# A token shift by an address offset, LayerNorm rows on ScalarE and new issue orders in a two-layer local-attention kernel

## What was changed

Norms, shift, gates, taps and the issue orders.

- The rows of both LayerNorms ahead of the layers are normed by ScalarE (scale and bias of an activation) and no longer by GpSimd; GpSimd makes the bias, mean times reciprocal deviation.
- The shift DMAs ahead of `tin` are gone. The unshifted block is transposed, and the copies that leave PSUM write the upper 64 channels one column further right into a buffer that holds a whole sequence. So `hi` and `lo` are two instructions each, of 64 partitions.
- The sigmoid of the gates waits for its own parameters alone; the mask `choose` has a semaphore of its own.
- The taps are multiplied and copied in two halves. The second multiply of a spectral product alone waits for the negated spectrum.
- All issue orders are new. TensorE's has 13 warmups ahead of its first other step (17 before), `fwda0` ahead of `taps0`, and 70 warmups in all (69 before).

```diff
 SP_ORDER = """
-shift_in0 shift_in1 shift_v0 shift_in2 shift_in3 load_next1 shift_v1 shift_in4 shift_v2 shift_in5 mlp_in0 shift_v3
...
+load_next1 shift_v0 shift_v1 shift_v2 mlp_in0 shift_v3 shift_v4 mlp_in1 shift_v5 shift_v6 mlp_in2 shift_v7 shift_v8
...
+mlp_in7 store6 store7
 """
 PE_ORDER = """
-warmup0 warmup1 warmup2 warmup3 warmup4 warmup5 warmup6 warmup7 warmup8 warmup9 warmup10 warmup11 warmup12 warmup13
-warmup14 warmup15 warmup16 taps0 warmup17 tspec0 fwda0 warmup18 warmup19 warmup20 tspec1 backa0 warmup21 warmup22
-warmup23 warmup24 warmup25 warmup26 warmup27 warmup28 fwdb0 tin0 warmup29 warmup30 warmup31 qproj0 kproj0 tbias0
-warmup32 tin1 fwda1 backb0 warmup33 warmup34 kproj1 tq0 qproj1 vproj0 tk0 warmup35 score0 backa1 fwdb1 tpo0 tin2 tpe0
-warmup36 warmup37 vale0 valo0 vproj1 tk1 kproj2 tq1 qproj2 tin3 score1 vproj2 backb1 warmup38 tpo1 tpe1 tout0 valo1
...
-tpe15 mt6 tout14 tpo15 vale15 valo15 wout14 tout15 upc6 wout15 upa6 upb6 warmup58 warmup59 warmup60 warmup61 down6
-warmup62 warmup63 warmup64 warmup65 mt7 warmup66 upc7 upb7 upa7 warmup67 warmup68 down7
+warmup0 warmup1 warmup2 warmup3 warmup4 warmup5 warmup6 warmup7 warmup8 warmup9 warmup10 warmup11 warmup12 fwda0 taps0
+warmup13 warmup14 tspec0 warmup15 warmup16 warmup17 tspec1 backa0 warmup18 warmup19 warmup20 warmup21 warmup22
+warmup23 warmup24 warmup25 warmup26 warmup27 tin0 fwdb0 warmup28 kproj0 qproj0 tbias0 warmup29 tin1 fwda1 warmup30
+warmup31 warmup32 backb0 tk0 kproj1 qproj1 vproj0 tq0 warmup33 warmup34 score0 fwdb1 backa1 tpe0 tpo0 tin2 warmup35
+vale0 valo0 vproj1 tin3 tk1 kproj2 qproj2 tq1 warmup36 warmup37 score1 backb1 tpo1 vproj2 tpe1 warmup38 valo1 vale1
...
+valo14 mt6 tpe15 tout14 tpo15 vale15 valo15 wout14 tout15 upb6 wout15 upa6 upc6 warmup59 warmup60 warmup61 down6
+warmup62 warmup63 warmup64 warmup65 warmup66 mt7 warmup67 warmup68 upc7 upa7 upb7 warmup69 down7
 """
 ACT_ORDER = """
-gates0 ctaps0 negown0 wqkvhi0 negnext0 hi0 sqq0 sqk0 hi1 sqk1 cq0 sqq1 ck0 cv0 expe0 expo0 cpo0 cpe0 wonehi0 hi2 ck1
...
+gates0 ynorm0 ctaps0 ctaps1 negown0 wqkvhi0 ynorm1 negnext0 wonehi0 znorm0 hi0 ynorm2 sqk0 sqq0 hi1 ck0 sqk1 sqq1 cq0
...
 """
 DVE_ORDER = """
-init0 params0 grow0 grow1 grow2 grow3 grow4 grow5 init1 factors0 scatter0 scatter1 ystat0 own0 cmula0 wqkvlo0 cadda0
...
+init0 params0 ystat0 factors0 scatter0 grow0 grow1 grow2 grow3 grow4 scatter1 grow5 own0 cmula0 init1 cadda0 ystat1
...
 """
 POOL_ORDER = """
-init0 pads0 pads1 power1 power2 power3 power4 power5 power6 power7 power8 pads2 pads3 yrs0 ynorm0 yrs1 ynorm1 zrs0
...
+init0 power1 power2 power3 pads0 power4 pads1 pads2 power5 power6 power7 yrs0 power8 pads3 yrs1 zrs0 carried0 yrs2
...
 """
-
-
-def shift_parts(b):
-    return len(RUNS) + (1 if b else 0)
...
-        x3 = sb("x3", [P, NBLK, 3, DH])
-        x = x3[:, :, 1::-1, :]
+        x = sb("x", [P, NBLK, D])[:, :, :].rearrange("p r (a d) -> p r a d", a=2)
         y = x
         xa3 = sb("xa3", [P, NBLK, 3, DH])
         xa = xa3[:, :, 1::-1, :]
-        x_shifted = x3[:, :, 1:3, :].rearrange("p r a d -> p r (a d)")
         xa_shifted = xa3[:, :, 1:3, :].rearrange("p r a d -> p r (a d)")
-        hT = sb("hT", [P, 2, 2, P], F32R)
+        hT = sb("hT", [P, 2, 1 + LEN], F32R)
         sq = sb("sq", [P, 2 * INNER])
         spread = sq[:, :].rearrange("p (u g a c) -> p u g a c", u=2, g=GROUPS, a=TAPS)
         ss = sb("ss", [P, 2, 2 * HEADS])
...
         def halves(row):
             return row.rearrange("p (a d) -> p a d", a=2)
 
@@ -319,7 +318,7 @@
 
             sp.dma_start(par[:, :, :], T["par"]).then_inc(par_in, 16)
             load_x(0)
-            sp.dma_start(choose[:, :], T["choose"]).then_inc(par_in, 16)
...
-            def shift_in(m):
-                l, r, b = place(m)
-                if l == 0:
-                    need(sp, ln_done[1], r + 1)
-                else:
-                    need(sp, mlp_added, r // CB + 1)
-                need(sp, ht_mm, m - BLKS + 1)
-                if m == 0:
-                    sp.wait_ge(pad_done, N_PAD)
...
+                need(pe, taps_copied, 2 * issued["taps"])
                 need(pe, qt_copied, issued["tq"])
                 need(pe, even_copied, issued["tpe"])
                 need(pe, hidb_done, issued["upb"])
@@ -449,10 +434,10 @@
             def taps(s):
                 t_low_free()
                 pe.wait_ge(grown, DOUBLINGS + 1)
-                pe.wait_ge(spread_done, 2)
                 pe.wait_ge(ident_in, 16 * 2)
-                for g in range(GROUPS):
-                    for u in range(2):
+                for u in range(2):
+                    pe.wait_ge(spread_done, u + 1)
+                    for g in range(GROUPS):
                         nc.tensor.matmul(p_t[u * HALFSPAN:(u + 1) * HALFSPAN, g * TAPS * CHANNELS:(g + 1) * TAPS * CHANNELS],
                                          waves[:, g, 0:HALFSPAN], spread[:, u, g, :, :].rearrange("p a c -> p (a c)"),
                                          start=(g == 0), stop=True, skip_group_check=True)
@@ -462,7 +447,7 @@
...
-                need(pe, taps_copied, 1)
+                need(pe, taps_copied, c + 1)
...
             def tin(m):
                 l, r, b = place(m)
-                need(pe, xs_in[b], 16 * shift_parts(b) * (m // BLKS + 1))
+                if l == 0:
+                    need(pe, ln_done[1], r + 1)
+                else:
+                    need(pe, mlp_added, r // CB + 1)
                 small_free()
-                nc.tensor.transpose(p_in, x_shifted[:, r, :], ident[:, :]).then_inc(ht_mm, 1)
+                nc.tensor.transpose(p_in, x[:, r].rearrange("p a d -> p (a d)"), ident[:, :]).then_inc(ht_mm, 1)
 
             def project(m, part, out):
                 l = m // NBLK
                 need(pe, ht_copied, m + 1)
+                if m == 0:
+                    pe.wait_ge(pad_done, N_PAD)
                 if m % NBLK == 0:
                     pe.wait_ge(w_lo[3 * l + part], 1)
-                return split_product(out, lambda k: hT[:, m % 2, k, :],
+                return split_product(out, lambda k: hT[:, k, m % BLKS * P:(m % BLKS + 1) * P],
...
-                act.wait_ge(par_in, 16 * 2)
+                act.wait_ge(par_in, 16)
                 nc.scalar.activation(par[:, 0:2, :], par[:, 0:2, :], ACT.Sigmoid).then_inc(gate_done, 1)
...
+            def pair_norm(i, k):
+                need(act, ln_bias[k], i + 1)
+                for n in range(CB):
+                    r = i * CB + n
+                    nc.scalar.activation(x[:, r], halves(x1[:, r, :]), ACT.Identity, bias=ln_nm[:, i, k, n:n + 1],
+                                         scale=ln_rs[:, i, k, n:n + 1]).then_inc(ln_done[k], 1)
+
+            def ynorm(i):
+                pair_norm(i, 0)
+
+            def znorm(i):
+                pair_norm(i, 1)
+
             def ctaps(s):
                 need(act, taps_mm, 1)
-                nc.scalar.activation(tapsT[:, :, :].rearrange("p a (g c) -> p a g c", g=GROUPS),
-                                     p_t[:, 0:512].rearrange("p (g a c) -> p a g c", g=GROUPS, a=TAPS), ACT.Copy).then_inc(taps_copied, 1)
+                nc.scalar.activation(tapsT[:, 2 * s:2 * s + 2, :].rearrange("p a (g c) -> p a g c", g=GROUPS),
+                                     p_t[:, 0:512].rearrange("p (g a c) -> p a g c", g=GROUPS, a=TAPS)[:, 2 * s:2 * s + 2],
+                                     ACT.Copy).then_inc(taps_copied, 1)
...
             def hi(m):
                 need(act, ht_mm, m + 1)
-                need(act, q_mm, m - 1)
-                need(act, k_mm, m - 1)
-                need(act, v_mm, m - 1)
-                nc.scalar.activation(hT[:, m % 2, 0, :], p_in, ACT.Copy).then_inc(ht_hi, 1)
+                free = m - BLKS + (2 if m % BLKS < BLKS - 1 else 1)
+                need(act, q_mm, free)
+                need(act, k_mm, free)
+                need(act, v_mm, free)
+                nc.scalar.activation(kept(0, m), p_in[0:DH], ACT.Copy).then_inc(ht_hi, 1)
+                nc.scalar.activation(moved(0, m), p_in[DH:D], ACT.Copy).then_inc(ht_hi, 1)
...
+                    nc.vector.memset(hT[DH:D, :, 0:1].bitcast(F32), 0.0).then_inc(pad_done, 1)
...
                 need(dve, coef_done, 3)
-                dve.wait_ge(par_in, 16 * 2)
+                dve.wait_ge(choose_in, 16)
...
-            def multiply(kernel, at):
+            def multiply(kernel, at, negated):
 
                 tokens = p_v[:, :].rearrange("p (i n) -> p i n", i=2)
                 nc.vector.tensor_tensor(products[:, at, :].rearrange("p (i n) -> p i n", i=2), tokens,
                                         spectra[:, kernel, 0:1, :].broadcast_to([P, 2, SPAN]), ALU.mult)
+                need(dve, negated, 1)
...
             def lo(m):
-                need(dve, ht_hi, m + 1)
-                nc.vector.tensor_tensor(hT[:, m % 2, 1, :], p_in, hT[:, m % 2, 0, :].bitcast(F32),
-                                        ALU.subtract).then_inc(ht_copied, 1)
```

(103 more changed lines are left out.)

21 lines of the change are left out of this document (4 added, 17 removed).

## What the kernel has to compute

```python
x = x + attn_ref(layernorm(x), delta, alpha, beta, gamma, omega)   # a long convolution along the tokens, by FFT
x = x + ffn_ref(layernorm(x), wqkv, q_scale, k_scale, wo, ln_g, ln_b, w1, b1, w2, b2)

def shift_token(t):                      # second half of the channels comes from the token before
    t1, t2 = jnp.split(t, 2, axis=-1)
    t2 = jnp.pad(t2, ((0, 0), (1, 0), (0, 0)))[:, :-1]
    return jnp.concatenate([t1, t2], axis=-1)

def _layer(x, wqkv, qs, ksc, wo, lg, lb, w1, b1, w2, b2):      # twice
    q, k, v = jnp.split(shift_token(x) @ wqkv, 3, axis=-1)     # 8 heads of 64
    q, k = rotary_xpos(l2norm(q) * qs, l2norm(k) * ksc)
    x = x + local_attention(q, k, v) @ wo                      # windows of 64, look back one window
    h = layernorm(shift_token(x)) * lg + lb
    a, g = jnp.split(h @ w1 + b1, 2, axis=-1)
    return x + (a * gelu(g)) @ w2 + b2
```

## Where the time went without the edit

| what | us |
|---|---|
| median of 3 runs | 258.68 (258.66 to 259.58) |
| the profiled execution's own time | 258.45 |
| its span on the slowest core (core 6) | 256.3 |
| its spans on all cores | 237.5 to 256.3 |
| busy on core 6: PE, DVE, ACT, POOL | 248.1, 161.1, 147.4, 168.6 |
| share of TensorE (PE) in the chain that ended last | 94% |

### One profiled run, no edit

The page is one execution under the profiler, slowest core; times in us unless marked ns, Lnnn a source line. Parts: engine busy times, 40 slices in busy tenths (PEclk is TensorE's granted clock), DMA queues, the critical chain, the costliest instruction groups (busy, mean ns, idle before and its releaser), DMA issues.

```text
span 256.3 us, 6781 instructions; the slowest of 8 cores (237.5 to 256.3 us)
## 1 busy us (share of the span) xinstructions
PE 248.1 (97%) x2340; PEld 193.9 (76%) x2340; DVE 161.1 (63%) x377; ACT 147.4 (57%) x330; POOL 168.6 (66%) x164
## 2 busy tenths in 40 slices
...
DMA packets 13705, 11.42 MB, mean 45 GB/s; under 512 B 6845, under 2 KB 10858, under 8 KB 13674
## 3 DMA queue, kind: packets, MB, share of 16 engines
...
HBM read 5.70 MB, written 0.52 MB: 24 GB/s over the span
## 4 chain that ended last, share of the span: by engine, by line
PE 94%; DMA 1%; ACT 1%; DVE 1%; issue 1%; SPq 0%; POOL 0%; DVEq 0%; POOLq 0%
PE p_s L446 14%; PE p_qk L399 10%; PE p_v L399 8%; PE p_qk L617 7%; PE p_small L645 7%; PE p_s L592 6%; PE p_t L399 5%; PE p_small L689 5%; PE p_v L482 4%; PE p_small L499 3%; PE p_v L636 3%; PE p_t L560 3%; PE p_t L601 3%; PE p_t L567 3%; PE p_t L608 3%; PE p_s L581 2%
## 5 line engine op out<-in xcount | busy, mean ns | idle before, releaser
L1226 POOL TENSOR_TENSOR rn<-ss,minus_half 128x16 f32<-128x16 f32 x16 | 46.6, 2910 | 7.4 <-DVE ss L1033 6.3
L446 PE MATMUL p_s<-minus_half 128*16 128x256 f32 x138 | 40.8, 432 | 0.9 <-POOL minus_half L1134 0.9
L781 ACT ACTIVATE pS<-p_s,nmax 128x128 f32<-128x128 f32 x128 | 35.6, 387 | 9.2 <-DVE nmax L1037 9.2
L1209 POOL TENSOR_TENSOR qk<-t,rn 128x512 f32<-128x512 f32 x32 | 33.6, 1069 | 1.2 <-POOL rn L1226 1.0
L399 PE MATMUL p_qk<-wqkv,hT 128*128 128x512 f32 x96 | 30.1, 442 | 0.0
L1037 DVE TENSOR_REDUCE nmax<-p_s 128x4 f32<-128x512 f32 x32 | 21.0, 687 | 14.5 <-PE p_s L592 14.5
L1199 POOL TENSOR_TENSOR t<-t 128x512 f32<-128x512 f32 x16 | 20.5, 1279 | 13.6 <-DVE t L1007 13.6
L1204 POOL TENSOR_TENSOR t<-t 128x512 f32<-128x512 f32 x16 | 20.4, 1275 | 10.9 <-DVE t L1007 10.9
L1003 DVE TENSOR_TENSOR t<-p_qk,tab 128x512 f32<-128x512 f32 x32 | 21.9, 686 | 6.4 <-ACT sq L748 3.5
L446 PEld LDWEIGHTS p_s<-minus_half 128*16 128x16 f32 x138 | 12.0, 103 | 18.4 <-issue 11.1
L617 PE MATMUL p_qk<-Vs,pT 128*64 128x65 f32 x256 | 21.1, 238 | 2.8 <-DMA Vs<-V 2.4
...
## 6 DMA issues: line engine op xcount, KB each, us to landing
...
```

The costliest lines, as they stand in the source:

```text
L446: nc.tensor.matmul(p_s[0:2 * HEADS, 512:512 + 2 * P], minus_half[:, :], minus_half[:, 0:1].broadcast_to([P, 2 * P]), start=True, stop=True)
L781: last = nc.scalar.activation(pS[:, m % 2, j, :], p_s[:, j * P:(j + 1) * P], ACT.Exp, bias=nmax[:, m % 2, j:j + 1])
L1209: return nc.gpsimd.tensor_tensor(qk[:, m % 2, cols].rearrange("p (h d) -> p h d", d=DH), t1[:, m % 2, cols].rearrange("p (h d) -> p h d", ...
L1226: nc.gpsimd.tensor_tensor(rn[:, m % 2, :], ss[:, m % 2, :], minus_half[:, :], ALU.pow).then_inc(rn_done, 1)
```

## A guess before measuring

TensorE's work at its clock was taken as the bound. Slowest undisturbed core 239.8 us, less 0.5 for shorter waits, plus 2.15 from span to time, made 241.5 us; range 239.5 to 258.8 us.

## Timing with the edit

The edit saved 6.0% of the run time.

| what | before | after |
|---|---|---|
| median, us (10 runs each, one chip) | 258.53 (257.42 to 259.58) | 243.03 (242.18 to 245.28) |
| ratio after to before | | 0.9403, 95% interval 0.9361 to 0.9445 |
| spans of the cores in the profiled run | 237.5 to 256.3 | 239.3 to 240.8 |
| busy on the slowest core: PE, DVE, ACT, POOL | 248.1, 161.1, 147.4, 168.6 | 229.6, 167.2, 156.4, 161.5 |

What follows compares the result with a forecast made beforehand.

Steps and rivals of the forecast that it cites:

- The step that decided: TensorE on cores 6 and 7: whether they still lose their clock; all cores staying near 1.00 held somewhat likelier than not.
- the slowest undisturbed core: Slowest of cores 2 to 5, which kept their clock at 0.986 or more: 239.8 us, the base of the sum.
- the new order parts the dense groups: TensorE's head: one dense group goes ahead of the taps, warmups stand between the others; all cores then likely near 1.00.
- The small term: TensorE's chain: 0.5 us saved by shorter waits, since the time from fewer early warmups comes back later.
- The shift DMAs: DMA queue: what the change removes there, as from DVE and POOL, was said to lie off the slowest core's chain.
- Four warmups fewer at the head: TensorE ahead of the taps: about 1.7 us less, given back since the list has one warmup more in all.
- 0.21 us for a light record: TensorE's warmups: eight records of 0.21 us each, giving about 1.7 us for four warmups.
- eight norms for ScalarE: ScalarE: gets eight norms and sixteen more short copies, yet stays far from full.
- the strongest way to slower: TensorE's denser head brings the clock's fall at 10 us rather than 20, some 50 us more of it: about 262 us.
- the 2.15 us: Whole kernel: 2.15 us added to go from a core's span to the measured time.
- The rival: TensorE's clock grant falls again wherever work is dense: about 258.2 us, chance about 4 in 10.

## Review

### Why the prediction was right, and where its steps missed

**The main cause.** The kernel became faster because TensorE no longer loses its clock, and it keeps the clock because of where one group of matmuls stands in its list. Before, the spectra of the taps and the first forward transform ran side by side (2.05 and 1.79 us), 1.4 us of warmups followed, then two more dense groups; at about 20 us the granted clock of two cores fell from 1.00 to 0.81 (between the engine's half and full speed) and was back only at about 178 us, and those cores needed 256.3 us where others needed 237.5 to 239.8. After the change all cores of the profiled run have a mean clock of 0.98 or more and need 239.3 to 240.8 us. With TensorE's list alone set back to the old grouping, in the kernel after, the time was 261.18 us, and in all of 9 runs four or six cores lost their clock (means of 0.87 to 0.88), while two kernels with the transform ahead of the taps lost it in none of 10 runs on the same chip. With the transform alone moved ahead of the taps, in the kernel before, it was 244.8 us and no loss in 9 runs, on a chip where the kernel before lost the clock in 9 of 12 runs and had a median of 258.12 us.

**The step that decided, right.** The prediction said that the gain is the clock of two cores and little else, took the slowest undisturbed core (239.8 us), and forecast 241.5 us with 239.5 to 258.8 as its range. Measured were 243.03 us, and a gain of 15.5 us against the forecast 17.2 us. That the clock would be kept it held only somewhat likelier than not, and its range took in both outcomes (241.5 and 258.2 us), so this half of it was a bet that came out.

**Why the clock is kept, right in direction, too broad in its words.** It said that the new order parts the dense groups. In both profiles with a loss, four dense groups stood within 9.7 us, as two pairs with 1.4 us of light matmuls between. With the transform moved ahead of the taps only three are left in that stretch, and none of the 30 runs with such an order lost the clock. The warmups between those three aren't what keeps it: run without them, the kernel after had two dense groups side by side for 3.84 us, then 1.32 us of idle time, then the third, and kept its clock in 4 runs (244.74 us). Parting all four in their old place is the weaker guard: with 1.41 us of warmups in each of two gaps the kernel after kept its clock in 4 runs (245.99 to 249.51 us), but the kernel before with the same gaps lost it once in 4 (265.95 us).

**The small term, wrong in sign.** It kept 0.5 us for shorter waits. The cores that had never lost their clock became about 1 us slower (slowest 239.8 to 240.8 us), and where no core of the kernel before loses its clock that kernel takes 241.76 to 243.57 us, against 243.03 us after. So the sum is about 16.4 us for the clock (258.53 less 242.1, the median of those undisturbed runs) less 0.9 us; both are comparisons across chips. The term that was missed is the taps: the diff swapped two loops, and 64 matmuls that had taken 1.99 us took 3.71 us. With the loops swapped back the taps took 1.99 us and the kernel 241.25 us (240.96 to 241.65), 0.3% below the undisturbed kernel before on the same chip. The prediction had no term for the order of the taps.

In the old loop, neighbours write output rows 0 to 63 and 64 to 127 in turn; in the new one 32 in a row write the same half. One record takes 223 ns in both, so in the old loop they overlap about twice as much. The Trainium skill, "TensorE: Matmul & The Clock Gate", Part 3, says that small matmuls placed in different tiles of the array run at the same time, and that the place of the output picks the tile's column; the trace agrees, with 1.99 against 3.71 us for the same 64.

**The shift DMAs, wrong for the cores that matter afterwards.** The prediction called the removal of shift DMAs and of GpSimd's norms off the chain, which it read on the slowest core, where a slowed TensorE hid nearly every wait. On core 3 of the same execution, which kept its clock, the chain of waits of the kernel before shows the norm and the shift ahead of the first transposed block:

```profile
25.26 0.89 POOL x L1158 x2
...
26.45 2.05 DMA x<-x
...
28.54 0.33 PE p_small L529
```

On the six cores of the kernel before that kept their clock the first block is transposed at 28.36 to 29.05 us, on the eight of the kernel after at 27.60 to 28.39 us, so about 0.7 us is left of this: the slower taps took the rest. With the taps in their old order it is at 25.82 to 26.77 us, over 2 us ahead of before; the end is only 0.3 us earlier by the slowest profiled spans (239.5 against 239.8 us), and which later waits take the rest wasn't traced. No run put back the shift DMAs or GpSimd's norms alone, so what each is worth isn't shown.

**Four warmups fewer at the head, of no use.** They were to bring the taps forward by up to 1.7 us, given back later. The taps began at 11.36 us on the slowest core, against 11.18 us before: the transform, 2.02 us long, now stands in that place, and on that core they then waited 0.27 us more for VectorE's table `waves`. The prediction's 0.21 us for a light record is low too; six of them took 1.41 us. It also counted eight norms for ScalarE where there are sixteen (ScalarE went from 147.4 to 156.4 us busy and has 2% of the chain), and its 262 us for the strongest way to slower is a span (256.3 plus 5.7), without the 2.15 us that it adds elsewhere. None of these three moved the forecast.

**The rival.** It gave 4 in 10 to the clock falling again wherever work is dense. It didn't in any of the 11 runs of the kernel after; in the profiled one all eight cores ran at 1.00 between 80 and 200 us, with TensorE 98% busy. The Trainium skill, "TensorE: Matmul & The Clock Gate", Part 1, tells of a current limit that takes a die to 13/16 once three of its cores run dense matmuls; the level agrees with the 0.81 here, but the measured extent doesn't: with the old grouping in the kernel after, cores 0 to 5 fell while cores 6 and 7 stayed at 0.99; in the kernel before cores 6 and 7 fell while 4 and 5, of the same die, kept 1.00; and after the change eight busy cores kept 1.00.
